# Weighted sum of expert rows: two of eight token tiles on TensorE, loads reordered

### Which function is being tuned?

```python
x = x + 0.5 * ffn(layernorm(x), ...)
x = x + attention(layernorm(x), ...)
x = x + 0.5 * ffn(layernorm(x), ...)

def ffn(x, ...):                       # E = 32 experts, K = 4 of them per token
    top_vals, top_idx = top_k(x @ router_w.T + router_b, 4)
    rw = softmax(top_vals) * 1.8
    combine = einsum('tke,tk->te', one_hot(top_idx, 32), rw)
    g = silu(einsum('th,eih->tei', x, gate_w))
    u = einsum('th,eih->tei', x, up_w)
    routed = einsum('tei,ehi,te->th', g * u, down_w, combine)
    shared = silu(x @ shared_gate_w.T) * (x @ shared_up_w.T) @ shared_down_w.T
    return routed + shared
```

### Which lines change?

For six of the eight tiles the sum stays on VectorE. For tiles 6 and 7, ScalarE builds four diagonal 128x128 matrices each from the identity and the weights; TensorE multiplies them with the four loaded rows of each token and adds the products up in PSUM; VectorE then adds the 128x256 result to `x` in one instruction, tile 6 after the pair 2, 3 and tile 7 after the pair 4, 5. The loads go in the order 0, 1, 6, 2, 3, 7, 4, 5, and the stores in the order 0, 1, 2, 3, 6, 4, 5, 7. For the new semaphores, `attention_output` takes over four that the stage before it has used and that are cleared in between.

```diff
--- before.py
+++ after.py
@@ -886,48 +886,79 @@
     g = lambda n: S["sem"](f"ffn_{n}")
     rows_in = [g(f"rows_in{u}") for u in range(BUF)]
     added, stored = g("added"), g("stored")
-    gu_ps, y_ready = g("gu_ps"), g("y_ready")
+    gu_ps, y_ps, y_ready = g("gu_ps"), g("y_ps"), g("y_ready")
+
+    ORDER = (0, 1, 6, 2, 3, 7, 4, 5)
+    BY_PE = (6, 7)
+    home = {t: n % BUF for n, t in enumerate(ORDER)}
+    again = {t: n // BUF + 1 for n, t in enumerate(ORDER)}
+    diag = S["work"][:, NT * D:NT * D + 2 * K * P].rearrange("p (t k n) -> p t k n", t=2, k=K)
+    ps_sum = S["bank"][2:4]
+    diag_ready, sum_ps, added_pe = g("diag_ready"), g("sum_ps"), g("added_pe")
 
     def sync(sp):
         for u in range(RING):
             uses = len(range(u, TILES, RING))
             sp.wait_ge(S["sem"](f"y_out{u}"), 16 * uses * (2 if tag == "b" else 1))
-        for j in range(NT):
-            if j == BUF - 1:
+        for n, t in enumerate(ORDER):
+            if n == BUF - 1:
                 sp.wait_ge(gu_ps, TILES + LATE)
-            if j >= BUF:
-
-                sp.wait_ge(added, 2 * K * ((j - BUF) // 2 + 1))
-            sp.dma_start(rows[j % BUF], res[j]).then_inc(rows_in[j % BUF], 16)
+            if n == BUF:
+
+                sp.wait_ge(added, 2 * K)
+            sp.dma_start(rows[home[t]], res[t]).then_inc(rows_in[home[t]], 16)
 
     def scalar(act):
-        for j in range(NT):
-            act.wait_ge(added, 2 * K * (j // 2) + 2 * K - 1 + j % 2)
-            act.dma_start(out[j], x[:, j, :]).then_inc(stored, 16)
+        act.wait_ge(y_ps, TILES + LATE)
+        for n, t in enumerate(BY_PE):
+            for k in range(K):
+                act.activation(diag[:, n, k, :], S["ident"][:], ACT.Copy,
+                               scale=S["mix"][:, t, k:k + 1]).then_inc(diag_ready, 1)
+        for j in range(0, NT - 2, 2):
+            for t in (j, j + 1):
+                act.wait_ge(added, K * j + 2 * K - 1 + t - j)
+                act.dma_start(out[t], x[:, t, :]).then_inc(stored, 16)
+            if j:
+                n = j // 2 - 1
+                act.wait_ge(added_pe, n + 1)
+                act.dma_start(out[BY_PE[n]], x[:, BY_PE[n], :]).then_inc(stored, 16)
         if tag == "b":
             act.wait_ge(stored, 16 * NT)
 
     def vector(dve):
         dve.wait_ge(y_ready, TILES + LATE)
-        for j in range(0, NT, 2):
+        for j in range(0, NT - 2, 2):
             for k in range(K):
                 for t in (j, j + 1):
                     if k:
                         dve.wait_ge(added, K * j + 2 * k - 1 + t - j)
                     else:
-                        dve.wait_ge(rows_in[t % BUF], 16 * (t // BUF + 1))
-                    dve.scalar_tensor_tensor(out=x[:, t, :], in0=rows[t % BUF][:, k, :],
+                        dve.wait_ge(rows_in[home[t]], 16 * again[t])
+                    dve.scalar_tensor_tensor(out=x[:, t, :], in0=rows[home[t]][:, k, :],
                                              scalar=S["mix"][:, t, k:k + 1], in1=x[:, t, :],
                                              op0=ALU.mult, op1=ALU.add).then_inc(added, 1)
-
-    return sync, vector, scalar
+            if j:
+                n = j // 2 - 1
+                dve.wait_ge(sum_ps, n + 1)
+                dve.tensor_tensor(x[:, BY_PE[n], :], x[:, BY_PE[n], :], ps_sum[n][:, 0:D], ALU.add).then_inc(added_pe, 1)
+
+    def tensor(pe):
+        for n, t in enumerate(BY_PE):
+            pe.wait_ge(rows_in[home[t]], 16 * again[t])
+            pe.wait_ge(diag_ready, K * (n + 1))
+            for k in range(K):
+                mm = pe.matmul(ps_sum[n][:, 0:D], diag[:, n, k, :], rows[home[t]][:, k, :], start=(k == 0),
+                               stop=(k == K - 1))
+            mm.then_inc(sum_ps, 1)
+
+    return sync, vector, scalar, tensor
 
 
 def routed_experts(nc, S, d, tag, out_d):
 
     way_sync, way_vector, way_gpsimd, way_scalar, way_tensor = route(nc, S, d, tag)
     tiles_sync, tiles_vector, tiles_gpsimd, tiles_scalar, tiles_tensor = expert_tiles(nc, S, tag)
-    sums_sync, sums_vector, sums_scalar = combine(nc, S, tag, out_d)
+    sums_sync, sums_vector, sums_scalar, sums_tensor = combine(nc, S, tag, out_d)
     with nc.Block() as block:
         @block.sync
         def _(sp):
@@ -956,6 +987,7 @@
         def _(pe):
             way_tensor(pe)
             tiles_tensor(pe)
+            sums_tensor(pe)
 
 
 ATT = [("kt", (NC, 2 * C)), ("qt", (NC, 2 * C)), ("r", (NC, 2 * DK)), ("eta", (NC, 2))]
@@ -1614,7 +1646,8 @@
             body(NC - 1, 1, False)
 
 
-ATT_AGAIN = ("att_step", "att_var_ready", "att_rstd_ready", "att_w_in", "att_row_in")
+ATT_AGAIN = ("att_step", "att_var_ready", "att_rstd_ready", "att_w_in", "att_row_in", "att_xt_ps", "att_xt_ready",
+             "att_summed", "att_norm_ready")
 GROUPS_OUT = ((0, 1, 2, 3), (4, 5, 6), (7,))
 POOL_GATES = 3
 
@@ -1632,11 +1665,11 @@
     bank = S["bank"]
     g = lambda n: S["sem"](f"att_{n}" if f"att_{n}" in ATT_AGAIN else f"out_{n}")
     o_out, row_in, q_in, qh_in, x1_in = g("o_out"), g("row_in"), g("q_in"), g("qh_in"), g("x1_in")
-    centred, sq_ps, ss_done = g("centred"), g("sq_ps"), g("ss_done")
+    centred, sq_ps, ss_done = g("centred"), g("sq_ps"), g("summed")
     var_ready, rstd_ready = g("var_ready"), g("rstd_ready")
     scaled, b_done, w_done, gated, ot_ps, ot_ready, y_ps = (
-        g("scaled"), g("b_done"), g("w_done"), g("gated"), g("ot_ps"), g("ot_ready"), g("y_ps"))
-    step, unit, w_in = g("step"), g("unit"), g("w_in")
+        g("scaled"), g("b_done"), g("w_done"), g("gated"), g("xt_ps"), g("xt_ready"), g("y_ps"))
+    step, unit, w_in = g("step"), g("norm_ready"), g("w_in")
     added_pool, gated_pool = g("added_pool"), g("gated_pool")
 
     pairs = lambda t: t.rearrange("p (h f e) -> p h f e", f=2, e=DK)
```

### What did one profiled run look like?

The page is one execution under the profiler, slowest core; times in us unless marked ns, Lnnn a source line. Parts: engine busy times, 40 slices in busy tenths (PEclk is TensorE's granted clock), DMA queues, the critical chain, the costliest instruction groups (busy, mean ns, idle before and its releaser), DMA issues. The chain is left out here.

```text
span 744.7 us, 27091 instructions
## 1 busy us (share of the span) xinstructions
PE 566.8 (76%) x8782; PEld 388.3 (52%) x8783; DVE 490.6 (66%) x1987; ACT 282.9 (38%) x1044; POOL 300.0 (40%) x457
## 2 busy tenths in 40 slices
PE   3985999999956971466666666602898899999991
PEld 3773555555534540366565666602768455555551
DVE  5561666666665349588888888888565366656647
ACT  1450333333313441466666666512344233333320
POOL 5114677777410015122222222255011577777630
PEclk8675999999987995555555555555876799999996
DMA  7998222223163111900111100120100222223208
GB/s 265 347 332 302 70 88 92 83 85 88 38 233 108 57 58 50 123 8 22 27 28 28 28 6 23 28 58 0 48 38 1 71 84 86 90 82 88 68 31 281
DMA packets 53130, 67.85 MB, mean 91 GB/s; under 512 B 24438, under 2 KB 45654, under 8 KB 52000
## 3 DMA queue, kind: packets, MB, share of 16 engines
q1 hardware_dynamic: 38352, 38.47, 17.3%
q0 software_dynamic: 9216, 21.00, 9.3%
q10 hardware_dynamic: 5520, 7.87, 3.0%
HBM read 49.46 MB, written 22.02 MB: 96 GB/s over the span
## 5 line engine op out<-in xcount | busy, mean ns | idle before, releaser
L1471 PE MATMUL bank<-work 32*32 32x16 f32 x6112 | 120.8, 227 | 67.4 <-ACT work L1394 44.0
L1471 PEld LDWEIGHTS bank<-work 32*32 32x32 f32 x6112 | 110.4, 152 | 77.7 <-issue 77.5
L791 PE MATMUL bank<-w_gu,work 128*64 x384 | 138.1, 504 | 2.1 <-issue 1.4
L791 PE MATMUL bank<-work 128*64 128x384 f32 x384 | 138.2, 504 | 0.0
L632 POOL DMA_INDIRECT res_d<-work,put x96 | 98.5, 1026 | 66.2 <-DVE work L658 51.0
L626 POOL DMA_INDIRECT work<-xln_d,take x84 | 85.0, 1012 | 32.0 <-issue 24.4
L817 PE MATMUL bank<-work 128*64 128x256 f32 x384 | 92.4, 381 | 0.0
L817 PE MATMUL bank<-w_d,work 128*64 x384 | 92.3, 381 | 0.0
L673 DVE COPY work<-w_gu 128x768 f32 x96 | 57.6, 600 | 41.4 <-issue 31.5
L791 PEld LDWEIGHTS bank<-w_gu,work 128*64 128x64 f32 x384 | 49.3, 139 | 65.1 <-issue 64.4
L650 DVE TENSOR_TENSOR work<-work,bank 128x192 f32<-128x192 f32 x104 | 36.4, 350 | 60.9 <-ACT work L732 60.8
(11 more groups left out here) (220 smaller groups left out, 1091.3 us busy)
## 6 DMA issues: line engine op xcount, KB each, us to landing
w_gu<-w_gu_in SPq DMA_DIRECT2D x3, 3456.0 KB, 28.3
work<-res_d SPq DMA_DIRECT2D x16, 512.0 KB, 5.5
w_d<-w_d_in SPq DMA_DIRECT2D x3, 1152.0 KB, 30.7
xln_d<-work SPq DMA_DIRECT2D x16, 128.0 KB, 1.8
w_gu<-w_gu_in ACTq DMA_DIRECT2D x1, 1920.0 KB, 11.5
w_d<-w_d_in SPq DMA_DIRECT2D x3, 576.0 KB, 35.0
work<-xln_d,take POOLq DMA_INDIRECT x96
res_d<-work,put POOLq DMA_INDIRECT x96, 2.4
```

The source lines that it names most:

```text
L791: mm = pe.matmul(ps_gu[v][q, 0:2 * I], xt[:, v, f * P + q.start:f * P + q.stop], w, start=(f == 0), stop=(f == DH - 1), tile_position=(0, ...
L1471: mm = pe.matmul(out[q, f], lhs[q, f], rhs[q, f], start=start and f == 0, stop=stop and f == 1, skip_group_check=True, tile_position=(b, b))
```

### How fast was the old version?

| what | before |
|---|---|
| median of 3 runs | 748.6 us (745.99 to 751.28) |
| the profiled execution, its own time | 746.49 us |
| its span in the profile | 744.7 us |
| busy share: TensorE / VectorE / ScalarE / GpSimd | 76% / 66% / 38% / 40% |
| granted TensorE clock, mean over the span | 0.762 |

### Faster or slower?

Faster: a run takes 1.0% less time than it did.

The median of four runs each fell from 749.35 us (745.99 to 751.28) to 741.85 us (738.71 to 742.16), a ratio of 0.9895 with a 95% interval of 0.985 to 0.9941. The profiled execution took 742.16 us, with a span of 740.4 us (before: 744.7 us) and a mean granted TensorE clock of 0.785 (before: 0.762).

A forecast was written before the change was run, and what follows sets the result against it. The prediction took the DMA queue's loads to bound both combines, so about 4.7 us less VectorE work becomes waiting: about 0.2 us gained per combine, 0.4 us in all. It forecast 748.0 us, range 744.8 to 750.8 us.

The forecast's parts named there:

- the best case: In the two combines: if the loads land early enough, the full gain gives 744 us, still within 1%.

### Why was the prediction wrong?

The forecast was 748.0 us, between 744.8 and 750.8 us, from the two combines alone. Measured were 741.85 us against 749.35 us. The forecast had the time fall by 0.6 us, within the combines; that it fell at all was luck, since the combines together gained nothing.

**The main cause.** The largest part of the fall that a run confirms lies in a stage that the diff does not touch. Just before its scan, the attention block has a stage in which VectorE writes keys and differences, and GpSimd takes each difference further once a bias row is loaded. That stage took 23.7 us instead of 25.8 us. GpSimd began 0.7 us later in it, VectorE ran its operations at 0.42 us each instead of 0.94 us, and GpSimd followed undisturbed. That the late start of GpSimd is enough was shown by itself: with the old combines and only one added wait of GpSimd, the stage took 23.7 us and the program 743.15 us against 746.02 us (ratio 0.9966, 0.9941 to 0.999). The same wait in the kernel after left the stage at 23.7 us.

Why GpSimd began late is read from the traces and was not tried by itself. The eight products that the change adds in the first combine lengthen TensorE's program. A 16 KB transfer of code, which came 11.8 us into that stage, now came 1.9 us into it, beside the load of the bias row, and the row landed after 3.8 us instead of 3.1 us. Overlap alone is not enough. With eight products whose results nobody reads, the transfer ended 2.3 us into the stage, the row landed after 3.2 us and the stage took 25.8 us. With six such products it ended at 2.7 us, the row landed after 4.0 us and the stage took 23.7 us. In the traces with the products of the change in the first combine it ended at 2.8 or 2.9 us and the row landed after 3.8 to 4.2 us. Fewer products went with the short stage, which speaks for the place of the code and against the amount of TensorE work; each is one trace.

**The second part came along.** In the traces with the short stage before the scan, the loop over the experts in the second feed-forward block took 145.1 to 145.6 us, in those with the long one 146.3 to 147.0 us, also where only the wait of GpSimd was added. The windows view (us, busy PE, PEld, DVE, ACT, POOL, PEclk, DMA share, GB/s) shows the loop's start, first before, where its first matmul stands at 582.7 us:

```profile
582.70:588.10 5.40, 5.37 (x17) 1.79 (x17) 0.91 (x2) 0.61 (x2) 3.78 (x4) 0.50 0.37 97
588.10:592.00 3.90, 3.47 (x24) 1.88 (x24) 2.41 (x7) 1.92 (x6) 1.89 (x2) 1.00 0.36 90
```

and after, where it stands at 579.4 us:

```profile
576.00:579.40 3.40, 0.97 (x6) 0.40 (x4) 0.00 (x0) 0.72 (x2) 2.65 (x3) 0.95 0.39 116
579.40:582.50 3.10, 3.06 (x10) 1.28 (x12) 0.00 (x0) 0.21 (x2) 2.33 (x3) 0.50 0.31 90
582.50:588.00 5.50, 5.08 (x32) 2.37 (x30) 3.39 (x9) 2.06 (x7) 3.41 (x4) 1.00 0.41 114
```

The granted clock went from 1.2 to 2.4 GHz about 5.4 us after the first matmul before, and about 3.1 us after it in the kernel after; TensorE was busy nearly all of that time in both. Of the loop's 1.6 us, 1.1 us lie in this start. Over the nine traces (before, after and seven variants) the rise came 5.3 to 5.4 us after the first matmul where the loop took 147.0 us, 4.3 us where it took 146.3 us, and 2.5 to 3.1 us where it took 145.1 to 145.6 us. No run separates this part from the short stage, so it is a finding of the traces and not a proof.

**Point by point.** The prediction had three steps.

1. *The loads stand behind VectorE, so the freed VectorE work turns into waiting, about 0.2 us gained per combine.* Right in kind: VectorE waited 2.5 us for loads in the second combine, and its blocks lasted 12.56 and 13.13 us against 12.76 us twice, 0.2 us shorter and 0.4 us longer. About 2.4 us less work per combine bought nothing. With the new order the combine waits for its 4.2 MB of loads.
2. *TensorE and ScalarE have their products and matrices ready in time; eight products take 1.99 us, or perhaps 4 us at half the clock.* Right that they were ready: the trace shows no wait of VectorE for them. The price was misread. Each product leaves two entries in the profile (8,814 after against 8,782 before, 32 more for 16 products), so the eight entries of 1.99 us were four products. The four products of a tile took 1.99 to 3.60 us; nothing hung on it.
3. *So the program changes by the sum of the two combines, 0.4 us, and even the best case is 744 us.* This step failed. It put the change of every other stage at nothing without a reason, and the range's lower end of 744.8 us held only what the combines could give. In the two traces the stages between the combines became shorter by 2.1 us (before the scan), 1.4 us (the scan) and 1.6 us (the second loop over the experts).

**What stays open.** With the new combine in the first block alone the program took 741.69 us against 746.34 us (ratio 0.995), with it in both and GpSimd late 742.16 us against 746.02 us (0.9945). That is about 4 us, of which the 2.1 us of the one stage are confirmed; the 1.6 us of the experts loop go with them in the traces. The first comparison's 7.5 us rests on four runs each and a median before of 749.35 us, which the later comparisons, with 31 and 29 runs before, did not repeat; so some 3 us of it are best read as scatter.

The scan ranged from 185.1 to 188.8 us over the nine traces. The two kernels that lack the diff's edit of the four semaphores in `attention_output` have the longest, 188.6 and 188.8 us; the seven that have it took 185.1 to 187.2 us. In the same two, 54 and 56 of 64 small VectorE operations (128x8) took 0.25 us, in the others 32 to 45, and most of the rest 0.15 us. So the semaphores may have brought some of the scan's 1.4 us. With them alone the program took 745.2 us against 746.34 us, a difference not clear of noise.

And eight products whose results nobody reads, with all sums left to VectorE, brought 742.94 us against 746.34 us (0.9954, 0.9928 to 0.998), although the one trace taken shows the long course before the scan: whether other executions took the short one, or whether TensorE's work in the combine helps elsewhere, stays open.

### What carries over to other kernels?

A few instructions more on TensorE came here with a code transfer at another point of a later stage, and that stage, in which two engines compete, took another course. A change of 1% with nothing to show for it in its own stage asks for a stage by stage comparison before it is credited. Where VectorE and GpSimd work on the same chain, fix who goes first with a wait rather than leave it to a load's landing: here one wait was worth 0.3%. And work taken from an engine gains nothing where, as in these combines, the DMA engines already move 370 GB/s and more and the last load feeds the last sum.

### What did the runs show of the hardware that was not expected?

VectorE and GpSimd slowed each other: VectorE's 128x256 operations took 0.94 us instead of 0.42 us when the two took turns, and a GpSimd operation that takes 0.72 us undisturbed took 4.01 us when VectorE was ahead of it. The page "SBUF — State Buffer" of the Trainium skill, section "SBUF: two separate sides", says that the two share a pair of ports as an exclusive lock, held for a whole instruction, with the other blocked meanwhile. The trace agrees with the blocking in the 4.01 us, in which ten VectorE operations went through. Where the two took turns it agrees only in part: a round of two operations of each took 1.73 us, less than the 0.67 and 1.49 us that the two pairs take alone, one after the other. Why GpSimd took turns when it started 3.5 to 3.7 us into the stage and waited out VectorE's series when it started 4.2 to 4.5 us into it, no run here shows.

Code transfers are visible in the traces: 16 KB packets of 0.9 to 2.0 us on a queue of their own (q8), running beside the kernel's loads. The page "Runtime: NRT & Kernel Launch" of the Trainium skill, section "Instruction fetch mechanics", says that an engine's sequencer fetches its program in 16 KiB blocks through its own DMA queue, at a cost mostly hidden. The packet size agrees on q8; a second queue of instructions, q14, carried packets of 8 KB. That the transfer costs something is read from the overlap: in the four traces in which it ended 2.7 to 2.9 us into the stage, the row landed after 3.8 to 4.2 us, in the others after 3.0 to 3.2 us. Here the late row came out as a gain by accident.
